# Decoder layer on one core: Mamba groups unrolled and overlapped, attention's context and output products moved in the order

## What was changed

In Mamba the loops over the groups are written out. The next group's rows are normalised between the tiles of the present scan (row_norm), turned after the last tile's products (row_turn, into banks 2 and 3), and its time steps are projected (time_steps) before the present group's last output product. The output product is kept in zs, which frees nrm. The x projection writes five banks in place of four, so only its last block waits for an eviction. In attention the following group's normalisation (att_norm) and the normalisation ahead of the gate (gate_rows) go from VectorE to ScalarE, with the bias -mean/std formed by VectorE for all rows at once. The context's transposes stay behind units 5, 9 and 13, while the output product of a tile moves from unit 4t+6 to 4t+9 (the third tile's to unit 15); the gate's steps come one unit later, and the following group's two transposes stand together at units 6 and 7. The early expert pass is as before.

```diff
+        XBANK = (0, 2, 3, 4, 5, 0)
...
             sm = {k: v[:, :, :] for k, v in small.items()}
-            with dve.Fori(0, B) as b:
-
-                dve.memset(state[0:NS, :], 0.0).then_inc(S["state_ready"], 1)
-                dve.memset(pre[:, :, 0:TAPS - 1], 0.0).then_inc(dve_step, 1)
-                dve.wait_ge(dve_step, 1)
-                dve.sem_clear(dve_step)
-                with dve.Fori(0, GPB) as gi:
-                    g = dve.snap(b * GPB + gi)
-
+            def row_norm(g, j):
+
+                i = TG * g + j
+                if j == 0:
                     dve.wait_ge(S["nT_ps"], KB * g + 1)
-                    dve.wait_ge(S["h_done"], TG * g + 1)
-                    dve.sem_inc(dve_pad, 1)
-                    for j in range(TG):
-                        i = TG * g + j
...
-                        ins = TS(nrm[:, j, :], HR[:, ds(i, 1), :].squeeze(1), mean[:, ds(i, 1)], rstd[:, ds(i, 1)],
-                                 ALU.subtract, ALU.mult)
-                        c(ins) if j < TG - 1 else ins.then_inc(S["n_ready"], 1)
-                    for k in range(KB):
-                        dve.wait_ge(S["nT_ps"], KB * g + k + 1 + 1)
-                        TS(nT[:, k, :], bank(k), col("ln1w", k), col("ln1b", k), ALU.mult, ALU.add).then_inc(S["nT_ready"], 1)
-                    def convolve(blocks):
-
+                ins = TS(nrm[:, j, :], HR[:, i, :], mean[:, i:i + 1], rstd[:, i:i + 1], ALU.subtract, ALU.mult)
+                c(ins) if j < TG - 1 else ins.then_inc(S["n_ready"], 1)
+
+            def row_turned(g):
+                for k in range(KB):
+                    dve.wait_ge(S["nT_ps"], KB * g + k + 1 + 1)
+                    TS(nT[:, k, :], bank(2 + k), col("ln1w", k), col("ln1b", k), ALU.mult, ALU.add).then_inc(S["nT_ready"], 1)
+
+            def dt_raw(g):
+                dve.wait_ge(S["dt_ps"], g + 1 + 1)
+                c(TT(sm["raw"], bank(7).rearrange("p (j h) -> p j h", j=TG)[:, :, P - NH:P],
+                     rowv[:, RO["dtb"]:RO["dtb"] + NH].unsqueeze(1).to_broadcast([P, TG, NH]), ALU.add))
+                f()
+                STT(sm["abs"], sm["raw"], -1.0, sm["raw"], ALU.mult, ALU.max).then_inc(S["dt_abs"], 1)
+
+            c(dve.memset(pre[:, :, 0:TAPS - 1], 0.0))
+            for j in range(TG):
+                row_norm(0, j)
+            row_turned(0)
+            dt_raw(0)
+            for g in range(NG):
+                b = g // GPB
+                if g % GPB == 0:
+                    dve.memset(state[0:NS, :], 0.0).then_inc(S["state_ready"], 1)
+
...
+                convolve((2, 3))
+                convolve((4, 5))
+
+                dve.wait_ge(S["conv_done"], XB * g + XB + 1)
+                dve.sem_inc(dve_pad, 1)
+                if (g + 1) % GPB:
                     c(dve.tensor_copy(pre[:, 0:IB, 0:TAPS - 1], pre[:, 0:IB, GW:GW + TAPS - 1]))
                     c(dve.tensor_copy(pre[0:NS, IB:XB, 0:TAPS - 1], pre[0:NS, IB:XB, GW:GW + TAPS - 1]))
...
+                else:
+                    c(dve.memset(pre[:, :, 0:TAPS - 1], 0.0))
...
+                dve.wait_ge(S["c_exp"], g + 1 + 1)
+                dve.wait_ge(S["z_act"], TG * g + TG + 1)
+                before(0)
+                weights(0)
+                for j in range(TG):
+                    if j + 1 < TG:
+                        before(j + 1)
+                        if g + 1 < NG:
+                            row_norm(g + 1, j)
+                            if j == TG - 2:
+                                row_norm(g + 1, TG - 1)
+                    main(j)
+                if g + 1 < NG:
+                    row_turned(g + 1)
+
+                dve.wait_ge(S["ss_ready"], TG * g + TG + 1)
+                TS(sv[:, :], ss[:, :], 1.0 / DI, EPS, ALU.mult, ALU.add).then_inc(S["rms_var"], 1)
+                if g + 1 < NG:
+                    dt_raw(g + 1)
+                dve.wait_ge(S["rms_std"], g + 1 + 1)
+                dve.sem_inc(dve_pad, 1)
+                for j in range(TG):
+                    i = TG * g + j
+                    dve.wait_ge(S["op_ready"], i + 1 + 1)
+                    STT(HR[:, i, :], zs[:, j, 0:D], srs[:, j:j + 1], HR[:, i, :], ALU.mult, ALU.add).then_inc(S["h_done"], 1)
+                restart()
...
 
 
                     if j == 1 and following is None:
                         dve.wait_ge(S["c_std"], 1 + 1)
+                        dve.sem_inc(dve_pad, 1)
+                        STT(anb[:, 0:NT - TG], mean[:, 0:NT - TG], -1.0, rstd[:, 0:NT - TG], ALU.mult, ALU.mult).then_inc(S["a_nb"], 1)
...
                     c(ins) if j < TG - 1 else ins.then_inc(S["d_n"], 1)
 
+            def gate_shift(gg):
+
+                dve.wait_ge(S["d_std"], gg + 1 + 1)
+                dve.wait_ge(S["rows_gone"], gg + 1)
+                dve.sem_inc(dve_pad, 1)
+                c(dve.tensor_copy(rowx[:, :, D], tokid[:, ds(TG * gg, TG)]))
+                STT(gnb, gmean, -1.0, grstd, ALU.mult, ALU.mult).then_inc(S["d_nb"], 1)
...
-            def gate_slots(gg):
-
-                dve.wait_ge(S["cw_ready"], gg + 1 + 1)
+            def gate_positions(gg):
+
                 dve.wait_ge(S["pos_ps"], gg + 1 + 1)
                 dve.sem_inc(dve_pad, 1)
                 c(TT(pos, ps[:, 0, 0:TG * E].rearrange("p (j e) -> p j e", j=TG),
                      run.unsqueeze(1).to_broadcast([P, TG, E]), ALU.add))
                 f()
                 TT(run, run, ps[:, 0, TG * E:(TG + 1) * E], ALU.add).then_inc(S["pos_taken"], 1)
+
+            def gate_slots(gg):
+                dve.wait_ge(S["cw_ready"], gg + 1 + 1)
+                f()
                 c(TT(pick, oh, pos.unsqueeze(2).to_broadcast([P, TG, 3, E]), ALU.mult))
                 f()
...
             def att_group(g, following, gated):
 
                 for u in range(16):
+                    if gated is not None and u == 9:
+                        gate_positions(gated)
                     if u % 4 == 1 and u > 4:
                         att_normalise(g, u // 4 - 1)
-                    if gated is not None:
-                        if u == 4:
-                            gate_top(gated)
-                        if u == 8:
-                            gate_slots(gated)
-                    if u % 4 == 3 and u > 4:
-                        att_output(g, u // 4 - 1)
+                    if u % 4 == 1 and u > 8:
+                        att_output(g, u // 4 - 2)
+                    if gated is not None and u == 5:
+                        gate_top(gated)
                     if u < 12:
                         att_scores(g, u + 4)
                     elif following is not None:
                         att_scores(following, u - 12)
-                    if g == EG and u in (9, 11, 13):
-                        early_table((u - 9) // 2)
-                    if following is not None and u in (1, 2):
-                        att_norm(following, 2 * u - 2)
-                        att_norm(following, 2 * u - 1)
+                    if u == 15:
+                        att_output(g, TG - 2)
+                    if g == EG and u in (10, 12, 14):
+                        early_table((u - 10) // 2)
                     if gated is not None:
                         if u == 0:
-                            gate_rows(gated)
-                        if u == 5:
+                            gate_shift(gated)
+                        if u == 6:
                             gate_select(gated)
-                        if u == 6:
+                        if u == 7:
                             gate_weights(gated)
+                        if u == 9:
+                            gate_slots(gated)
                 att_normalise(g, TG - 1)
                 if following is None:
                     take_rows(0)
...
                     pp = P if k < IB else NS
                     act.wait_ge(S["x_ps"], XB * g + k + 1 + 1)
 
-                    A(xbc[0:pp, k, :], ps[0:pp, k % 4, :], ACT.Copy, scale=tap(k, TAPS - 1))
-                    A(pre[0:pp, k, TAPS - 1:TAPS - 1 + GW], ps[0:pp, k % 4, :], ACT.Copy).then_inc(S["x_ev"], 1)
+                    A(xbc[0:pp, k, :], ps[0:pp, XBANK[k], :], ACT.Copy, scale=tap(k, TAPS - 1))
+                    A(pre[0:pp, k, TAPS - 1:TAPS - 1 + GW], ps[0:pp, XBANK[k], :], ACT.Copy).then_inc(S["x_ev"], 1)
+
+                act.wait_ge(S["h_done"], TG * g + 1)
 
                 def gate(j):
                     act.wait_ge(S["z_ps"], TG * g + j + 1 + 1)
                 def out_kept(j):
 
                     act.wait_ge(S["op_ps"], TG * g + j + 1 + 1)
-                    A(nrm[:, j, :], ps[:, 1, 0:D], ACT.Copy).then_inc(S["op_ready"], 1)
+                    A(zs[:, j, 0:D], ps[:, 1, 0:D], ACT.Copy).then_inc(S["op_ready"], 1)
 
                 before(0)
                 for j in range(TG):
                 act.sem_inc(act_pad, 1)
                 A(grstd, gstd, ACT.Exp, scale=-0.5).then_inc(S["d_std"], 1)
 
+            def gate_rows(gg):
...
+                ins.then_inc(S["d_n"], 1)
```

(176 more changed lines are left out.)

124 lines of the change are left out of this document (26 added, 98 removed).

## What the kernel has to compute

```python
def _mamba2(x, ...):                      # x: layer-normalised rows
    zxbcdt = jnp.einsum('bld,ed->ble', x, in_proj_w)
    z, xBC, dt_raw = ...                  # 512, 640 and 8 columns
    dt = jax.nn.softplus(dt_raw + dt_bias)
    xp = jnp.pad(xBC, ((0, 0), (D_CONV - 1, 0), (0, 0)))
    xBC = _silu(sum(conv_w[:, k] * xp[:, k:k + L, :] for k in range(D_CONV)) + conv_b)
    # scan over the rows: h = exp(dt*A)*h + dt*xs*B ; y = h*C
    y = (y + D_param * xs) * _silu(z)
    y = y * lax.rsqrt(jnp.mean(y * y, -1, keepdims=True) + EPS) * norm_w
    return jnp.einsum('ble,de->bld', y, out_proj_w)

x0 = _layernorm(x); h = x0 + _mamba2(_layernorm(x0) * ln1_w + ln1_b); h = h + _mlp(_layernorm(h) * ln2_w + ln2_b)
x = x + h
x = x + cross_attention(_layernorm(x), ctx, masks)
n = _layernorm(x)
topw, sel = jax.lax.top_k(n @ Wg, 3)      # then softmax of topw
y = sum over the 3 experts e of w_e * (gelu(n @ Wup[e] + bup[e]) @ Wdown[e] + bdown[e])
x = x + y
```

## Baseline

| | |
|---|---|
| time, median of 3 | 1155.71 us (1150.77 to 1157.83) |
| the profiled execution, its time | 1154.6 us |
| its span | 1152.8 us |
| granted TensorE clock, mean | 0.957 |
| TensorE matmul busy | 994.2 us (86%) |
| VectorE busy | 541.8 us (47%) |
| ScalarE busy | 430.7 us (37%) |
| GpSimd busy | 332.7 us (29%) |

### Profiler output for the unedited kernel

One profiled execution on the slowest core, in us unless ns is written; L12 is line 12 of the kernel. 1 busy time (PEld: TensorE's weight loads), 2 busy tenths in 40 slices (PEclk: granted clock), 3 DMA queues, 4 the chain that ended last, 5 costly groups with the idle time before them and its releaser, 6 DMA issues.

```text
span 1152.8 us, 18765 instructions
## 1 busy us (share of the span) xinstructions
PE 994.2 (86%) x5692; PEld 771.3 (67%) x5693; DVE 541.8 (47%) x1289; ACT 430.7 (37%) x892; POOL 332.7 (29%) x272
## 2 busy tenths in 40 slices
PE   0887897888977999697888889889999999999995
PEld 0445454454553666476667678788888889889995
DVE  6664765666754332586768874611111111111111
ACT  1432623525222222254444445433443344334442
POOL 1151250431600111253374745432221222122221
PEclk9988898898998999899999999999999999999998
DMA  9999800000000000000020422464444453644221
GB/s 328 300 277 275 227 0 0 0 0 0 0 0 1 0 0 1 1 1 20 1 76 1 145 92 81 136 206 122 111 116 108 115 140 96 177 114 111 42 37 23
DMA packets 82727, 100.36 MB, mean 87 GB/s; under 512 B 7040, under 2 KB 76160, under 8 KB 82688
## 3 DMA queue, kind: packets, MB, share of 16 engines
q1 hardware_dynamic: 72464, 86.05, 25.6%
q0 software_dynamic: 10224, 13.83, 6.7%
HBM read 53.92 MB, written 45.94 MB: 87 GB/s over the span
## 4 chain that ended last, share of the span: by engine, by line
PE 55%; DVE 19%; DMA 10%; issue 9%; ACT 2%; POOL 2%; DVEq 1%; POOLq 0%; SPq 0%; ACTq 0%
PE ps L1712 12%; PE ps L1701 10%; DMA out_x<-scr 8%; PE ps L1553 5%; PE ps L1561 5%; DVE reg L479 5%; PE ps L1660 3%; DVE scr L784 2%; PE ps L1509 2%; PE ps L1494 2%; DMA scr<-slots 2%; PE ps L1650 2%; PE ps L1472 1%; PE ps L1427 1%; PE ps L1485 1%
## 5 line engine op out<-in xcount | busy, mean ns | idle before, releaser
L1227 ACT ACTIVATE reg<-ps,bup 128x128 f32<-128x128 f32 x440 | 161.5, 368 | 251.3 <-PE ps L1701 221.9
L1712 PE MATMUL ps<-r,reg 128*128 128x256 f32 x880 | 209.1, 380 | 1.6 <-DVE scr L833 1.5
L1701 PEld LDWEIGHTS ps<-scr,r 128*128 128x128 f32 x1760 | 205.0, 192 | 6.8 <-issue 4.1
L1701 PE MATMUL ps<-scr,r 128*128 128x128 f32 x1760 | 206.4, 275 | 2.5 <-issue 2.5
L1373 POOL DMA_INDIRECT out_x<-scr x55 | 86.3, 1568 | 327.0 <-DVE scr L833 223.7
L1712 PEld LDWEIGHTS ps<-r,reg 128*128 128x128 f32 x880 | 158.6, 190 | 20.0 <-DVE scr L833 2.8
L813 DVE COPY scr<-ps 128x256 f32<-128x256 f32 x56 | 23.8, 425 | 199.9 <-PE ps L1691 199.9
L1327 POOL TENSOR_TENSOR scr<-scr,smx 128x616 f32<-128x616 f32 x64 | 78.9, 1233 | 105.2 <-DVE smx L789 104.8
L1660 PE MATMUL ps<-reg,scr 128*128 128x128 f32 x640 | 86.5, 286 | 9.0 <-DVE scr L797 8.0
L1660 PEld LDWEIGHTS ps<-reg,scr 128*128 128x128 f32 x640 | 81.0, 201 | 13.0 <-issue 7.7
L830 DVE TENSOR_TENSOR scr<-ps,bdn 128x256 f32<-128x256 f32 x55 | 23.4, 425 | 113.1 <-POOLq L1378 72.5
(11 more groups left out here) (247 smaller groups left out, 1398.4 us busy)
## 6 DMA issues: line engine op xcount, KB each, us to landing
slots<-scr SPq DMA_DIRECT2D x12, 2421.0 KB, 26.6
r<-in_Wup SPq DMA_DIRECT2D x16, 1024.0 KB, 5.8
r<-in_Wdown SPq DMA_DIRECT2D x16, 1024.0 KB, 8.5
scr<-slots SPq DMA_DIRECT2D x56, 134.5 KB, 2.1
X<-in_x SPq DMA_DIRECT2D x4, 512.0 KB, 6.2
out_x<-X SPq DMA_DIRECT2D x4, 512.0 KB, 3.0
bdn<-in_bdown SPq DMA_DIRECT2D x16, 128.0 KB, 8.1
ctxR<-in_ctxR SPq DMA_DIRECT2D x1, 1280.0 KB, 9.2
```

Source lines behind the costliest of these rows:

```text
L1227: A(eT[:, m, :], bank(2 + m % 4, TW), ACT.Gelu, bias=bup[s][:, m:m + 1]).then_inc(S["d_gel"], 1)
L1701: ins = mm(bank(2 + m % 4, TW), wup[s][:, c, m * P:(m + 1) * P], xT[:, c, :], start=(c == 0), stop=(c == KB - 1))
L1712: ins = mm(ps[:, 6 + r, 0:D], eT[:, m, r * P:(r + 1) * P], wdn[s][:, m, :], start=(m == 0), stop=(m == HB - 1))
```

## On the chip

The edit saved 2.7% of the run time.

The kernel after takes 1125.03 us (median of 4 runs, 1122.37 to 1126.79), against 1156.77 us before in the same comparison: a ratio of 0.9734, with a 95% interval of 0.9693 to 0.9774. The experiments' medians and ratios are of fast runs alone, which leaves out two executions far above the others, of 1222.42 and 3583.77 us. The profiled execution of the kernel after took 1122.37 us.

What follows compares the result with a forecast made beforehand. It took one serial chain of all engines to bound Mamba's boundaries, and VectorE most of attention. 1155.7 - 15 (Mamba) - 8 - 2 (attention) = about 1131 us, 1112 to 1149 in 8 of 10 cases; faster by over 1% 0.83.

Steps and rivals of the forecast that it cites:

- The boundary in Mamba: Mamba, between groups: x projection begins near 184.2 in place of 190.06, about 6 us at each of three boundaries, 18 in all.
- The normalisation moved into the scan: Mamba's scan: the moved normalisation loads VectorE, on the chain there; 1 us a boundary taken back, leaving 15 us net.
- Wider banks for the x projection give nothing: Mamba's x projection: wider banks for x gain nothing, because the convolution on VectorE sets that stretch.
- the row normalisations that leave VectorE: Attention: six sets, three for the gate and three for following groups, 15.5 us of VectorE work, gain 8 us.
- the later output product: Attention: the output product no longer waits for ScalarE's copy of the context, gain 2 us.
- Half of VectorE's work on the path: Attention: of the 15.5 us of work leaving VectorE, half was taken as on the chain, 8 us.
- its strongest way to a slower kernel: Attention: normalisations on ScalarE delay exponents, 2.58 us per set; with Mamba's gain lost, near 1170 us; slower by over 1%: 0.05.
- The stages behind pass the gain on: Expert stage: does the same work and starts earlier by the full sum, nothing tying its begin to a fixed point.
- the term of the order: Attention: 2 us for the moved output product that no longer waits for ScalarE's copy of the context.

## Looking back

### Why the prediction was right, and which terms were off

The main cause of the gain is that in Mamba the next group's preparation (normalisation, transposes, time steps) no longer stands as one serial chain between two groups. A boundary is the time from the end of a group's last tile's products to the first product of the next group's x projection. The three boundaries fell from 14.5, 15.9 and 14.5 us to 7.5, 7.5 and 7.6, 22.3 us of the 32.2 by which the span fell. With the Mamba half of the change alone the kernel took 1132.91 us, a ratio of 0.9822 to before. With the loops written out but the preparation left at the group's end, the boundaries stayed at 14.4, 13.8 and 14.4 us, so writing out the loops was worth 2.3 us of the 22.3 and the overlap with what follows from it 20.0. That kernel as a whole took 1137.09 us, 12.1 more than with the overlap. This is less than 20.0, as the overlap also lengthens the groups' own work, by 4.0 us in these profiles; the rest of the difference was not traced. The second cause is in attention: moving its row normalisations from VectorE to ScalarE gave the 9.3 us there (with them back on VectorE attention took 236.4 us, against 225.1 after and 234.4 before).

Point by point:

- **The boundary in Mamba: right in mechanism, too small in size.** The prediction took 6 us off each of three boundaries; measured were 7.1, 8.4 and 6.9. It placed the transposes, the eviction, the time steps and the output product in the order in which they then ran, but took their durations from the chain before, where the time steps last 3.78 us. That duration belonged to the serial chain itself: TensorE had been idle for 4.06 us in it, and the granted clock of the time steps was 0.50 (1.2 GHz). With TensorE kept busy it was 1.00 (2.4 GHz), and they took 2.05 us. Over three boundaries that is 5.2 us, more than the 4.3 by which the measured 22.3 exceed the 18 forecast. The Trainium skill, in TensorE: Matmul & The Clock Gate, section "What's actually happening", says that the array's default is half of the clock and that activity releases it; the trace agrees, with 0.50 after the idle time and 1.00 where filler products or real ones took its place.
- **What the clock is worth was measured by itself.** Four products that nobody reads, put into the wait of the kernel before, brought the time steps to 1.00 and took 4.9 us off the boundaries and 2.7 us off the x projections and convolutions behind them, 7.6 us in all, with nothing overlapped. The ratio of that kernel, 0.9937 (0.9908 to 0.9966), is 7.3 us of the whole. Mamba as a whole gained 21.3 us behind its first x product, so the clock alone is about a third of it. How the overlap and the clock share what both act on was not separated. The gain does not mean that the clock is full throughout: in the third group of the kernel after it fell to 0.50 in the last tile, where 16 products took 3.68 us in place of 2.00. And the first group's time steps, behind the long idle time of the start, took 3.78 us in the kernel after too; its trace holds no clock record before 38 us.
- **The normalisation moved into the scan: about right.** The prediction took back 1 us a boundary for the four normalisations that now stand in the tile-by-tile part of a group. From the first transposition of the convolved rows to the end of the last tile's products, a group with the normalisations in it took 38.9 us on average (37.6 to 41.1, nine groups of three kernels), and the same groups without them 37.8 (36.6 to 38.3, fifteen groups of five kernels). That is 1.2 us a boundary, inside a scatter that is larger. From the first x product to the last tile's products the four groups of the kernel after are together only 1.1 us longer than before, since the faster x products give 2.6 us back, a term that the prediction did not have. The VectorE time that was moved grew far more than its price. Groups of instructions of VectorE, busy us and mean ns of one. First the kernel with the loops written out and the normalisations left at the group's end:

```profile
L461 DVE TENSOR_SCALAR nrm<-HR,mean,rstd 128x256 f32<-128x256 f32 x12 | 4.1, 406 | 0.0
```

The kernel after, where they stand in the scan:

```profile
L461 DVE TENSOR_SCALAR nrm<-HR,mean,rstd 128x256 f32<-128x256 f32 x12 | 16.0, 1355 | 0.0
```

- The same twelve instructions take 16.0 us in place of 4.1. The timeline of after shows what runs beside two of them. VectorE's line (start us, us):

```profile
150.34 3.29 DVE L461 TENSOR_SCALAR nrm<-HR,mean,rstd 128x256 f32<-128x256 f32 x2
```

GpSimd's lines in the same stretch:

```profile
150.18 1.04 POOL L1347 TENSOR_TENSOR scr<-scr,cexp 128x512 f32<-128x512 f32 x1 [2.69 <-DVE scr L540]
151.17 1.09 POOL L1358 TENSOR_TENSOR scr<-scr,cexp 64x512 f32<-64x512 f32 x1
152.23 1.26 POOL L1353 TENSOR_TENSOR scr<-scr,rowv 128x512 f32<-128x512 f32 x1
```

- GpSimd works without a break from 150.18 to 153.49, and the two normalisations, 0.8 us of work, last until 153.63. The Trainium skill, in SBUF — State Buffer, section "SBUF: two separate sides", says that VectorE and GpSimd share a pair of ports as an exclusive lock, which an operation of VectorE in a two-port mode needs. The trace agrees in that these instructions take 406 ns with GpSimd idle and 1355 on average beside it; that the lock is the reason was not tested apart.
- **Wider banks for the x projection give nothing: held.** With the x products at the full clock, the stretch from the first of them to the first transposition of the convolved rows took 21.2 us with four banks (the kernel before with filler) and 21.2 us with five (the kernel after).
- **Attention: 10 us forecast, 9.3 measured, but split wrongly.** The prediction gave 8 us to the row normalisations that leave VectorE and 2 to the later output product, which should no longer wait for ScalarE's copy of the context. With the normalisations back on VectorE and the new order kept, attention took 236.4 us, against 225.1 with them on ScalarE and 234.4 before. So the move carries all of it, about 11 us in this pair of profiles, and the order nothing that stands out of the scatter; that the sum came out is in part luck. The wait for the copy was 1.4 us in all before and is 1.4 us after, and the output product in its new place waits 4.2 us for the positions that VectorE forms for the gate. With the new order and the normalisations on VectorE, TensorE's wait before the values fell from 8.0 to 1.2 us, but its wait for the scores' masks rose from 14.6 to 25.0; only with less work on VectorE did this come down, to 18.1. Half of VectorE's work on the path was too low a share: VectorE's busy time rose by 13.9 us when it took the normalisations back, and the stretch by 11.3. ScalarE bore the 24 normalisations (12.7 us busy) without a loss that shows in the stretch, as the prediction said; its strongest way to a slower kernel, exponents delayed behind them, did not come.
- **The stages behind pass the gain on: held.** The experts took 441.3 us before and 440.5 after, keys, values and MLP 147.3 and 149.1; the two halves by themselves gave ratios of 0.9822 and 0.9911, and their product, 0.9735, is the ratio of both, 0.9734.
- **Not forecast:** the first x product came 2.6 us earlier. In the four profiled kernels with Mamba's loops written out it begins at 35.3 to 36.0 us, in the four with loops at 36.1 to 38.2; this difference was not isolated.

So 25 us were forecast and 32 came. The missing 7 are 6.3 in Mamba (15 against 21.3) and 2.6 in the start-up, less the 0.7 us that attention fell short and the 1.0 us more in the stages behind. The mechanism was right in Mamba; its mis-sized terms are the durations read at the low clock, and in attention the term of the order was wrong.

### What to carry to other kernels

Where a serial chain between two groups leaves TensorE idle, look at the granted clock of the products behind it before their durations are used in a sum: once the idle time is filled, those products, and the first ones of the next stage, may take less than the trace before shows, down to about half (3.78 and 2.05 us here). When work is moved from an idle stretch of VectorE into one where GpSimd works, take its duration from instructions that already run beside GpSimd, not from where it stood, and then ask how much of it the path feels: here 12 us more of VectorE's time cost the groups about 3.6 us. And when several edits of one stage are forecast as separate terms, put one of them back: the sum can be right while one term carries everything.

### What the runs showed of the hardware

The low clock costs beyond the products that follow the idle time directly: in the kernel before, the granted clock was 0.50 in the time steps and still 0.83 in the first 3 us of the x projection, and four idle-time products removed both, 7.6 us over three boundaries. A product of 128x128 by 128x512 in float32 ran as two instructions of 0.43 us each at the full clock (six of them as 12 in 5.15 us). A row normalisation of 128x256 took VectorE 0.41 us alone and 1.36 us on average beside GpSimd, up to 2.36. Not every instruction of VectorE is slowed so: the statistics over the same 128x256 rows (BATCH_NORM_STATS2) took 0.43 us at most, also with GpSimd busy all the while. ScalarE did a row normalisation in 0.59 us, and in 0.60 at most beside GpSimd.
